# The first input block of a dense layer, made while the attention before it drains

## The chip, the cores and the metric

The kernel runs on one core of a Trainium2 chip. Its metric is the device time of one execution in microseconds (us), the median of several runs. An execution is TensorE (matmuls and transposes), VectorE and ScalarE (elementwise work, reductions, activations), GpSimd (elementwise work, powers) and SyncE (here only a queue that issues DMA transfers), each with its own instruction stream; they meet by semaphores.

## The reference

Two transformer layers act in turn on x of 16 batches, 256 rows and 512 features, in float32. The first is modulated by a condition:

```
gamma1, gamma2, scale1, scale2, shift1, shift2 = silu(cond) @ Wada.T + bada
x = x + attn(ln(x) * (scale1 + 1) + shift1) * gamma1     # 16 heads of 32, q and k normalised
h = gelu_tanh((ln(x) * (scale2 + 1) + shift2) @ Wfc1.T + bfc1)
x = x + (h @ Wfc2.T + bfc2) * gamma2                     # hidden width 2048
```

The second layer (rotary attention with one key head, gated dense layer, RMS norms with scales t @ tw1.T and t @ tw2.T) reads the result. It is not touched here.

## The kernel before, in words

Four stages follow one another, each a block in which every engine has its program and at whose end all engines meet: `attention_l0`, `mlp_l0`, `attention_l1`, `mlp_l1`. Each stage hands its result on through DRAM (`scratch["x1"]` from the first to the second). Float32 products are made from a high and a low part of each operand, in three matmuls (`split_products`, L97 to L99). Weights are loaded raw, rounded to the high part by ScalarE (`round`, L123) and reduced to the low part by VectorE (`rest`, L128), piece by piece (`ChunkWeights`).

The first attention takes one batch of 256 rows at a time, in a software pipeline over `b` from 0 to 16 (B = 16): in `body(b)` each engine does batch b's heads ("now"), the projections of b+1 ("front"), the normalisation of b+2 ("ahead") and the output projection of b-1 ("back"). The order on each engine is written out by hand in its `body`, and a waiting instruction holds all that stand behind it. So `body(14)` has no "ahead" any more, `body(15)` no "front", and `body(16)` is only the output projection of batch 15, the drain. TensorE's heads go: transposes of the probabilities (`transposes_p`, L727), `values` (L738, four heads in one), `scores` (L715), head transposes (`transposes_qk`, L702), `project_out` (L97 to L99 with `a_proj`). VectorE makes score maxima (L998), reciprocals (`denominators`, L1008), copies (`take_probs`, L1019), the bias of values (`take_v`, L966), low parts of the output (`output_low`, L1023) and the output bias (`add_bias`, L1031); GpSimd the divisions (`even`, L408) and the residual (`residual`, L414 and L417), for which SyncE loads gamma and x (`load_back`) and after which it stores.

The modulation vectors come from eight sections of weights. Three are done at the start. The other five (scale2, shift2, gamma2, tw1, tw2: numbers 3 to 7) are loaded in `body(15)` when the last value projection has been made, since they lie in the memory of the qkv weights. Each needs a product (`section_product`, L647), a copy of its rows (`take_rows`, L875), a fold (`section_fold`, L660 or L657) and a feature step (`by_feature`). Products and folds take four score banks of PSUM, and all five stand in the drain.

The dense layer takes blocks of two batches (512 rows), eight in all. A block has 16 chunks of the hidden width. Step s of a block: up-product of chunk s (12 matmuls into one of two PSUM banks), gelu and rounding of chunk s-1 on ScalarE, its low part on VectorE, down-product of chunk s-3 (12 matmuls). In steps 4 to 15 the next block is loaded, normalised and transposed beside it. The first block has no such cover: the stage opens with its load (four of 256 KB), statistics, root, normalisation, the load of 16 weight pieces on ScalarE's queue, the constants (b1, b2, the identity matrix) last on SyncE's, the rounding of three pieces, the transposes and the modulation; TensorE and ScalarE wait for the constants first. The other pieces are rounded in steps 0 to 5 of the first block, two or three in a step, ahead of that step's successor's gelu.

The parts quoted below are those that the change touches.

## Time and profile before

| | |
|---|---|
| median of 3 runs | 3126.01 us (3123.32 to 3126.7) |
| profiled execution | 3125.0 us, its span 3122.8 us |
| mean granted TensorE clock | 0.979 of full |
| busy: TensorE, VectorE, ScalarE, GpSimd | 95%, 43%, 42%, 28% of the span |
| first attention ends, dense layer begins | about 745.7 us |
| DMA | 185.39 MB, 59 GB/s over the span |

The profile is one execution on the chip. Spans are busy times of instructions; issuing a DMA does not count as busy. A granted clock of 1.00 is the full 2.4 GHz of TensorE, 0.50 is 1.2 GHz. A busy TensorE is not TensorE at its peak, as matmuls overlap. Lines such as L727 are those of the code above.

### The profile page before, as it was taken

How to read it: one execution, taken by the hardware profiler on the slowest of the kernel's cores; microseconds unless marked ns; L12 is line 12 of the kernel's file. 1: busy time of each engine (PE TensorE's matmuls, PEld its weight loads, DVE VectorE, ACT ScalarE, POOL GpSimd, SP SyncE). 2: the span in 40 equal slices, each digit the busy share in tenths (PEclk: the TensorE clock that was granted, in tenths of full speed). 3: DMA queues.
4: the chain of work that ended last, by engine and by line, in shares of the span. 5: the costliest groups of instructions: out<-in, count | busy, mean ns of one | idle time of the engine just before them, and what ended most of it. 6: DMA issues, size and time to landing. Idle time of an engine off the chain costs nothing. (4 is left out here: it accounts for less than half of the span.)

```text
span 3122.8 us, 45398 instructions
## 1 busy us (share of the span) xinstructions
PE 2970.6 (95%) x16020; PEld 2351.4 (75%) x16020; DVE 1342.9 (43%) x3634; ACT 1312.1 (42%) x3273; POOL 883.9 (28%) x744
## 2 busy tenths in 40 slices
PE   6899999996999999999599999699999999999999
PEld 4677777764787777787477777488887888888887
DVE  5777777764322222221366665343233332222222
ACT  4777777774322323222266666432222232111111
POOL 3788888872011111011255555200000000000000
PEclk9999999998999999999799999899999999999999
DMA  3011111125011110011211111411111141111111
GB/s 138 28 45 49 49 49 49 48 84 195 1 48 48 48 48 15 33 48 34 88 44 47 64 61 57 156 41 68 55 54 54 55 152 51 68 41 41 41 41 41
DMA packets 90847, 185.39 MB, mean 59 GB/s; under 512 B 10304, under 2 KB 12992, under 8 KB 88192
## 3 DMA queue, kind: packets, MB, share of 16 engines
q1 hardware_dynamic: 80544, 159.16, 14.9%
q10 hardware_dynamic: 10080, 23.34, 2.1%
q8 instruction: 130, 2.13, 0.3%
q14 instruction: 93, 0.76, 0.1%
HBM read 131.01 MB, written 51.45 MB: 58 GB/s over the span
## 5 line engine op out<-in xcount | busy, mean ns | idle before, releaser
L97 PE MATMUL m_psU<-m_hh,m_up_high 128*128 128x512 f32 x1024 | 409.7, 400 | 4.3 <-DVE m_hl L1456 4.3
L97 PE MATMUL m_psD<-m_down_high,m_uh 128*128 128x512 f32 x1024 | 405.6, 396 | 0.0
L98 PE MATMUL m_psU<-m_hl,m_up_high 128*128 128x512 f32 x1024 | 405.5, 396 | 0.0
L99 PE MATMUL m_psD<-m_down_high,m_ul 128*128 128x512 f32 x1024 | 405.4, 396 | 0.0
L99 PE MATMUL m_psU<-m_hh,m_up_low 128*128 128x512 f32 x1024 | 405.0, 396 | 0.0
L98 PE MATMUL m_psD<-m_down_low,m_uh 128*128 128x512 f32 x1024 | 405.0, 396 | 0.0
L2422 DVE TENSOR_TENSOR m_u<-m_psU,m_gate 128x512 f32<-128x512 f32 x128 | 88.6, 692 | 633.7 <-PE m_psU L99 633.6
L1351 ACT ACTIVATE m_act<-m_psU,m_b 128x512 f32<-128x512 f32 x128 | 88.0, 688 | 470.1 <-PE m_psU L99 470.0
L1460 DVE TENSOR_TENSOR m_ul<-m_act,m_uh 128x512 fp32r<-128x512 f32 x128 | 100.3, 784 | 381.0 <-ACT m_uh L1354 380.8
L510 ACT ACTIVATE a_prob<-a_prob,a_nmax 128x256 f32<-128x256 f32 x512 | 253.2, 498 | 25.9 <-DVE a_nmax L998 25.9
L408 POOL TENSOR_TENSOR a_prob<-a_prob,a_rd 128x512 f32<-128x512 f32 x208 | 232.9, 1138 | 107.4 <-DVE a_rd L1008 106.4
L2282 ACT ACTIVATE m_gate<-m_psG 128x512 f32<-128x512 f32 x128 | 76.6, 599 | 437.1 <-PE m_psG L99 437.1
L97 PE MATMUL a_psF<-a_qkv_high,a_hh 128*128 128x512 f32 (+1 forms) x640 | 244.9, 383 | 11.7 <-DVE a_qkv_low L128 6.5
L2287 ACT ACTIVATE m_uh<-m_u 128x512 fp32r<-128x512 f32 x128 | 81.0, 633 | 384.4 <-DVE m_u L2422 384.4
L97 PEld LDWEIGHTS m_psU<-m_hh,m_up_high 128*128 128x128 f32 x1024 | 192.7, 188 | 55.7 <-DVE m_hl L1456 10.3
L99 PE MATMUL a_psF<-a_qkv_high,a_hl 128*128 128x512 f32 (+1 forms) x640 | 231.9, 362 | 0.0
L98 PE MATMUL a_psF<-a_qkv_low,a_hh 128*128 128x512 f32 (+1 forms) x640 | 231.7, 362 | 0.0
L99 PEld LDWEIGHTS m_psU<-m_hh,m_up_low 128*128 128x128 f32 x1024 | 192.8, 188 | 47.1
L99 PEld LDWEIGHTS m_psD<-m_down_high,m_ul 128*128 128x128 f32 x1024 | 192.5, 188 | 47.1
L98 PEld LDWEIGHTS m_psD<-m_down_low,m_uh 128*128 128x128 f32 x1024 | 192.5, 188 | 46.3
L97 PEld LDWEIGHTS m_psD<-m_down_high,m_uh 128*128 128x128 f32 x1024 | 192.3, 188 | 46.5
L98 PEld LDWEIGHTS m_psU<-m_hl,m_up_high 128*128 128x128 f32 x1024 | 192.8, 188 | 45.0
(191 smaller groups left out, 5843.1 us busy)
## 6 DMA issues: line engine op xcount, KB each, us to landing
a_xin<-x SPq DMA_DIRECT2D x32, 512.0 KB, 4.6
a_xres<-x SPq DMA_DIRECT2D x64, 256.0 KB, 4.2
x<-a_y SPq DMA_DIRECT2D x64, 256.0 KB, 2.0
m_xin<-x SPq DMA_DIRECT2D x64, 256.0 KB, 5.0
m_xres<-x SPq DMA_DIRECT2D x64, 256.0 KB, 5.3
x<-m_y SPq DMA_DIRECT2D x64, 256.0 KB, 2.0
hidden<-m_h SPq DMA_DIRECT2D x8, 1024.0 KB, 5.0
x3h<-m_y SPq DMA_DIRECT2D x32, 256.0 KB, 2.2
```

The costliest lines, as they stand in the source:

```text
L97: eng.matmul(out, stat[0], mov[0], start=first, stop=False)
L98: eng.matmul(out, stat[0], mov[1], start=False, stop=False)
L99: return eng.matmul(out, stat[1], mov[0], start=False, stop=last)
L408: pool.tensor_tensor(p, p, rd[:, h % NP, :].unsqueeze(2).to_broadcast([P, TB, L]), ALU.mult)\
L510: ins = act.activation(prob[:, h % NP, qc, :], prob[:, h % NP, qc, :], ACT.Exp, scale=-1.0, bias=nmax[:, h % NP, qc:qc + 1], accum_out=den ...
L1351: act.activation(act32[:, j % 2, :], psU[j % 2][:, :], ACT.Gelu_apprx_tanh, bias=b1[:, j:j + 1]).then_inc(act_ready, 1)
L1460: dve.tensor_tensor(ul[:, j % 4, :], act32[:, j % 2, :], uh[:, j % 4, :].bitcast(F32), ALU.subtract).then_inc(ul_ready, 1)
L2282: act.activation(gate[:, j % 2, :], psG[:, :], ACT.Silu).then_inc(gate_ready, 1)
L2287: act.activation(uh[:, j % 4, :], u32[:, j % 2, :], ACT.Copy).then_inc(uh_ready, 1)
L2422: dve.tensor_tensor(u32[:, j % 2, :], psU[:, :], gate[:, j % 2, :], ALU.mult).then_inc(u32_ready, 1)
```

## The change

A class `DenseInput` takes over the dense layer's input steps, as they were, so that both stages can call them. Its large tiles (input, normalised input, the modulated block and its high and low parts, the up weights) get fixed addresses, and the first attention's tiles are put in another order, so that these addresses are those of attention tiles that are dead by the time: the input lies on the attention's input tile, the normalised block on its `xn` and `h32`, the modulated one on `hh`, `qk`, `hl` and `square`, the up weights on the attention's weights. The sections move to other parts of the qkv weights, and number 7 onto `unit`.

In `body(14)` SyncE loads the four tiles of the first block, ahead of batch 13's gamma and residual; VectorE makes the statistics and the four normalisations, GpSimd the roots. In `body(15)` SyncE loads b1, sections 3 and 4, the first three weight pieces, sections 5 and 6, then waits for the last head transposes and loads section 7; TensorE makes section 3's product between the values of heads 8 to 11 and the transposes of head 13, its fold and section 4's product ahead of those of head 15. In the drain TensorE makes the block's transposes (two ahead of the last values, two behind the first output projection), ScalarE the modulation and rounding and the roundings of three pieces, VectorE the low parts. The five sections now use two PSUM banks, one for products and one for folds; the other two are the transposes'. The dense layer's stage begins with the first block's step 0. Its pieces 3 to 15 are issued by SyncE, ahead of b2 and the identity matrix; TensorE waits for these two only at the next block's transposes.

```diff
+class DenseInput:
...
+    TT, T, NJ = 2 * TB, 2 * L, HID // P
...
+        self.xin = tile("xin", [P, self.TT, C])
+        self.xn = tile("xn", [P, self.TT, C])
+        self.h32 = tile("h32", [P, 2, self.T])
+        self.hh = tile("hh", [P, CC, self.T], F32R)
+        self.hl = tile("hl", [P, CC, self.T], F32R)
+        self.up = SplitTile(nc, None, "m0_up", self.NJ, C, at)
...
+        order = [("up", 0, 1), ("up", 1, 2), ("up", 2, 4), ("down", 0, 1), ("down", 1, 2), ("up", 4, 6), ("down", 2, 4), ("up", 6, 8),
+                 ("down", 4, 6), ("up", 8, 11), ("down", 6, 8), ("up", 11, 14), ("down", 8, 11), ("up", 14, 16), ("down", 11, 14),
+                 ("down", 14, 16)]
+        self.weights = ChunkWeights(sem, "w", {"up": self.up}, {"up": io["Wfc1T"], "down": io["Wfc2T"]}, order)
+    def load(self, sp, x, b, t):
+        wait(sp, self.xn_ready, (b - 1).count(self.TT, t + 1))
+        sp.dma_start(self.xin[:, t, :], x[bass.ds((b.value() * self.TT + t) * P, P), :]).then_inc(self.x_loaded[t], 16)
+    def roots(self, pool, b):
+        pool.wait_ge(self.var_ready, b.count(1, 1))
+        wait(pool, self.xn_ready, (b - 1).count(self.TT, self.TT))
+        pool.tensor_tensor(self.small["rstd"][:, :], self.small["var"][:, :], self.small["minus_half"][:, :], ALU.pow)\
+            .then_inc(self.rstd_ready, 1)
+    def statistics(self, dve, b, t):
+        TT = self.TT
+        dve.wait_ge(self.x_loaded[t], b.count(16, 16))
+        dve.bn_stats(self.stats[:, t, :], self.xin[:, t, :]).then_inc(self.stats_ready, 1)
+        dve.wait_ge(self.stats_ready, b.count(TT, t + 1))
+        wait(dve, self.xn_ready, (b - 1).count(TT, TT))
+        dve.memset(self.small["spacer"][:, :], 0.0)
+        dve.bn_aggr(self.mv[:, t, :], self.stats[:, t, :]).then_inc(self.mean_ready, 1)
+        if t == TT - 1:
+            dve.wait_ge(self.mean_ready, b.count(TT, TT))
+            wait(dve, self.rstd_ready, b.count(1, 0))
+            dve.tensor_scalar(self.small["var"][:, :], self.mv[:, :, 1], LN_EPS, None, ALU.add).then_inc(self.var_ready, 1)
+    def normalise(self, dve, b, t):
+        wait(dve, self.hT_ready, (b - 1).count(CC, CC))
+        dve.wait_ge(self.rstd_ready, b.count(1, 1))
+        dve.tensor_scalar(self.xn[:, t, :], self.xin[:, t, :], self.mv[:, t, 0:1], self.small["rstd"][:, t:t + 1], ALU.subtract, ALU.mult)\
+            .then_inc(self.xn_ready, 1)
+    def transposes(self, pe, ps, ident, b, c):
+        if c == 0:
+            pe.wait_ge(self.xn_ready, b.count(self.TT, self.TT))
+        wait(pe, self.h32_ready, b.count(CC, c - 1))
+        for t in range(self.TT):
+            last = pe.transpose(ps[:, t * P:(t + 1) * P], self.xn[:, t, c * P:(c + 1) * P], ident[:, :])
+        last.then_inc(self.hT_ready, 1)
+    def modulate(self, act, ps, b, c):
+        act.wait_ge(self.hT_ready, b.count(CC, c + 1))
+        wait(act, self.hl_ready, b.count(CC, c - 1))
+        for i in range(2):
+            ins = act.activation(self.h32[:, c % 2, i * L:(i + 1) * L], ps[:, i * L:(i + 1) * L], ACT.Identity,
+                                 bias=self.mod[:, 2 * b.value() + i, 1, c:c + 1], scale=self.mod[:, 2 * b.value() + i, 0, c:c + 1])
+        ins.then_inc(self.h32_ready, 1)
...
-        PRODUCT_BANK, FOLD_BANK = [0, 1, None, 0, 1, 0, 2, 3], [2, 3, None, 2, 3, 1, 0, 1]
+        PRODUCT_BANK, FOLD_BANK = [0, 1, None, 0, 0, 0, 0, 0], [2, 3, None, 1, 1, 1, 1, 1]
...
-                 enumerate([prob_base, prob_base + 4 * CC * C, pT_base] + [wqkv_base + 4 * CC * C * i for i in range(5)])]
+                 enumerate([prob_base, prob_base + 4 * CC * C, pT_base] + [wqkv_base + 4 * CC * C * i for i in (1, 2, 3, 5)] + [unit_base])]
...
+                    if b.value() == B - 2:
+                        sp.wait_ge(xn_ready, B * TB)
+                        for t in range(TB):
+                            sp.wait_ge(stored[t], 2 * 16)
+                        for t in range(dense.TT):
+                            dense.load(sp, scratch["x1"], At(0, 0), t)
                     if b.value() == B - 1:
                         sp.wait_ge(v_ready, B * TB)
-                        for i in range(EARLY, NM):
-                            load_section(i)
+                        sp.dma_start(dense.small["b1"][:, :], io["bfc1F"]).then_inc(dense.b1_loaded, 16)
+                        load_section(3)
+                        load_section(4)
+                        for n in range(3):
+                            dense.weights.load(sp, n)
+                        load_section(5)
+                        load_section(6)
+                        for t in range(TB):
+                            sp.wait_ge(unit_ready[t], B)
+                        sp.wait_ge(t_ready, B * NG)
+                        load_section(7)
...
+                    if b.value() == B - 2:
+                        dense.roots(pool, At(0, 0))
...
                         output_high(b - 1, 3)
+                    if b.value() == B:
+                        act.wait_ge(feat_ready, 5)
+                        act.wait_ge(v_ready, B * TB)
+                        for t in range(TB):
+                            act.wait_ge(unit_ready[t], B)
+                        for c in range(CC):
+                            dense.modulate(act, section_bank(2 + c % 2), At(0, 0), c)
+                            dense.high(act, At(0, 0), c)
+                        for n in range(3):
+                            dense.weights.round(act, n)
...
-                    if i == 5:
-                        pe.wait_ge(row_ready, 4)
-                    if i in (6, 7):
-                        pe.wait_ge(feat_ready, i - 2)
+                    if i > EARLY:
+                        pe.wait_ge(row_ready, i)
...
-                    if i == 7:
-                        pe.wait_ge(feat_ready, 6)
+                    if i > EARLY:
+                        pe.wait_ge(feat_ready, i)
...
+                    if front:
+                        project_k(b + 1, 0)
+                    if now:
+                        transposes_p(b, 0)
                     if b.value() == B:
-                        section_product(3)
-                        section_product(4)
-                    if front:
-                        project_k(b + 1, 0)
-                    if now:
-                        transposes_p(b, 0)
+                        dense.transposes(pe, section_bank(2), ident, At(0, 0), 0)
+                        dense.transposes(pe, section_bank(3), ident, At(0, 0), 1)
                     if back:
                         values(b - 1, 3)
                     if b.value() == B:
-                        section_fold(3)
+                        section_fold(4)
                         section_product(5)
...
                         project_out(b - 1, 0)
                     if b.value() == B:
-                        section_fold(4)
+                        dense.transposes(pe, section_bank(2), ident, At(0, 0), 2)
+                        dense.transposes(pe, section_bank(3), ident, At(0, 0), 3)
                         section_fold(5)
...
+                    if b.value() == B - 1:
+                        section_product(3)
                     if now:
                         transposes_p(b, 13)
                         transposes_p(b, 14)
+                    if b.value() == B - 1:
+                        section_fold(3)
+                        section_product(4)
+                    if now:
                         transposes_p(b, 15)
...
                     if b.value() == B:
-                        take_rows(3)
+                        by_feature(3)
...
+                    if b.value() == B - 2:
+                        dense.statistics(dve, At(0, 0), 0)
+                        dense.statistics(dve, At(0, 0), 1)
                     if later:
                         layer_norm(b + 2, 0)
                     if back:
                         output_low(b - 1, 3)
                     if b.value() == B:
-                        by_feature(3)
+                        by_feature(4)
                         take_rows(5)
-                        by_feature(4)
+                        dense.low(dve, At(0, 0), 0)
+                        dense.low(dve, At(0, 0), 1)
+                        by_feature(5)
+                        take_rows(6)
+                    if b.value() == B - 2:
+                        dense.statistics(dve, At(0, 0), 2)
+                        dense.statistics(dve, At(0, 0), 3)
                     if later:
                         layer_norm(b + 2, 1)
...
+                    if b.value() == B - 2:
+                        dve.wait_ge(hT_ready, 2 * B)
+                        dve.wait_ge(hh_ready, 2 * B)
+                        for t in range(dense.TT):
+                            dense.normalise(dve, At(0, 0), t)
                     if later:
                         normalise(b + 2, 1)
...
                     if back:
                         add_bias(b - 1, 0)
                     if b.value() == B:
-                        by_feature(5)
-                        take_rows(6)
+                        dense.low(dve, At(0, 0), 2)
+                        dense.low(dve, At(0, 0), 3)
+                        by_feature(6)
+                        take_rows(7)
                     if now:
                         denominators(b, 6)
                     if ahead:
...
                     if back:
                         add_bias(b - 1, 1)
                     if b.value() == B:
-                        by_feature(6)
-                        take_rows(7)
+                        dense.weights.rest(dve, 0)
                         by_feature(7)
+                        dense.weights.rest(dve, 1)
+                        dense.weights.rest(dve, 2)
                     if now:
                         denominators(b, 7)
                         even(b, 15)
+                    if b.value() == B - 1:
+                        take_rows(3)
...
-                for t in range(TT):
-                    load_front(At(0, 0), t)
-                for dst, src in [(b1[:, :], io["bfc1F"]), (b2[:, :], io["bfc2"].partition_broadcast(P)),
-                                 (ident[:, :], io["ident"])]:
+                for n in range(EARLY, len(weights.order)):
+                    weights.load(sp, n)
+                for dst, src in [(b2[:, :], io["bfc2"].partition_broadcast(P)), (ident[:, :], io["ident"])]:
                     sp.dma_start(dst, src).then_inc(consts_loaded, 16)
...
-                for n in range(len(order)):
-                    weights.load(act, n)
-                act.wait_ge(consts_loaded, 48)
+                act.wait_ge(dense.b1_loaded, 16)
...
-                for n in range(EARLY):
-                    weights.round(act, n)
-                for c in range(CC):
-                    modulate(At(0, 0), c)
...
-                pe.wait_ge(consts_loaded, 48)
...
-                for t in range(TT):
-                    statistics(At(0, 0), t)
-                for t in range(TT):
-                    normalise(At(0, 0), t)
-                weights.rest(dve, 0)
-                for c in range(CC):
-                    low_h(At(0, 0), c)
-                for n in range(1, EARLY):
...
```

## Rows read from the trace of the kernel before

**Rows 1.** Slices of 10 us; columns: busy us (instructions) by engine, granted clock, DMA share, GB/s

```profile
750.00:760.00 10.00, 0.31 (x2) 0.31 (x3) 4.70 (x14) 0.33 (x1) 1.02 (x1) 0.50 1.03 349
760.00:770.00 10.00, 8.47 (x30) 6.53 (x29) 4.68 (x7) 9.87 (x18) 0.00 (x0) 0.56 1.03 413
```

**Rows 2.** Waits, 690 to 800 us: engine, line, releaser; us in total, times, longest

```profile
PE m_psT L1397 <- DMA m_ident<-ident: 17.6, 1, 17.6
```

**Rows 3.** Timeline of ScalarE; columns: start us, length us, what, [idle before <-releaser]

```profile
745.66 1.35 ACTq L118 DMA_DIRECT2D m_up_raw<-Wfc1T  x3
...
761.67 1.00 ACT L1360 ACTIVATE m_h<-m_psT,mod 128x256 f32<-128x256 f32 x2
...
769.00 1.04 ACT L123 ACTIVATE m_up_high<-m_up_raw 128x1024 fp32r<-128x1024 f32 x1
770.07 1.28 ACT L1351 ACT_TABLE_LOAD   x1
771.36 0.69 ACT L1351 ACTIVATE m_act<-m_psU,m_b 128x512 f32<-128x512 f32 x1
```

**Rows 4.** Timeline of TensorE, dense layer's first up-chunks

```profile
765.07 0.78 PE L97 MATMUL m_psU<-m_hh,m_up_high 128*128 128x512 f32 x1
...
772.20 0.40 PE L99 MATMUL m_psU<-m_hh,m_up_low 128*128 128x512 f32 x1
...
775.33 0.47 PE L97 MATMUL m_psU<-m_hh,m_up_high 128*128 128x512 f32 x1
```

**Rows 5.** DMA issues between 689.0 and 689.5 us: KB each, us to landing

```profile
a_section<-WadaT SPq DMA_DIRECT2D x1, 1024.0 KB, 5.9
```

**Rows 6.** Timeline of VectorE, opening of the dense layer

```profile
749.07 0.69 DVE L1438 BATCH_NORM_STATS2 m_stats<-m_xin 128x6 f32<-128x512 f32 x1 [6.74 <-DMA m_xin<-x]
...
756.83 1.92 DVE L1451 TENSOR_SCALAR m_xn<-m_xin,m_mv,m_rstd 128x512 f32<-128x512 f32 x4 [1.20 <-POOL m_rstd L1323]
```

**Rows 7.** Timeline of VectorE, batch 14 of the first attention

```profile
654.51 0.42 DVE L1023 TENSOR_TENSOR a_oTl<-a_psF,a_oTh 128x256 fp32r<-128x256 f32 x1 [1.85 <-ACT a_oTh L523]
...
667.19 0.18 DVE L1008 RECIPROCAL a_rd<-a_den 128x4 f32<-128x4 f32 x1 [0.33 <-issue]
...
670.05 1.22 DVE L972 TENSOR_REDUCE a_ss<-a_square 128x32 f32<-128x1024 f32 x1 [0.69 <-ACT a_square L498]
...
671.40 0.68 DVE L966 TENSOR_TENSOR a_v<-a_psF,a_vbias 128x512 f32<-128x512 f32 x1
```

**Rows 8.** Timeline of TensorE, batch 14

```profile
672.19 1.07 PE L738 MATMUL a_psF<-a_pT,a_v 128*32 128x256 f32 x16 [0.45 <-DVE a_v L966]
```

**Rows 9.** Timeline of TensorE, batch 15 and the drain

```profile
703.57 0.60 PE L702 MATMUL a_psF<-a_ident,a_unit 128*128 128x128 f32 x4
...
721.19 0.66 PE L727 MATMUL a_psF<-a_ident,a_prob 128*128 128x128 f32 x4
...
723.23 1.92 PE L647 MATMUL a_psS<-a_section,a_silu 128*32 128x512 f32 x16
726.76 1.07 PE L738 MATMUL a_psF<-a_pT,a_v 128*32 128x256 f32 x16 [1.61 <-DVE a_pT L1019]
...
729.75 0.50 PE L97 MATMUL a_psF<-a_proj_high,a_oTh 128*128 128x512 f32 x1
...
735.35 0.51 PE L97 MATMUL a_psF<-a_proj_high,a_oTh 128*128 128x512 f32 x1
...
741.01 1.06 PE L660 MATMUL a_psS<-a_fold,a_rows 128*128 128x16 f32 x8 [0.81 <-DVE a_rows L875]
```

**Rows 10.** Timeline of GpSimd, last residuals of the first attention

```profile
720.82 1.27 POOL L414 TENSOR_TENSOR a_y<-a_y,a_gamma 128x512 f32<-128x512 f32 x1
...
739.21 1.27 POOL L414 TENSOR_TENSOR a_y<-a_y,a_gamma 128x512 f32<-128x512 f32 x1 [1.96 <-DVE a_y L1031]
```

**Rows 11.** Timeline of VectorE, the drain

```profile
738.43 0.69 DVE L1031 TENSOR_TENSOR a_y<-a_psF,a_pbias 128x512 f32<-128x512 f32 x1 [2.24 <-PE a_psF L99]
...
740.26 0.69 DVE L875 COPY a_rows<-a_psS 128x512 f32<-128x512 f32 x1 [0.80 <-PE a_psS L647]
```

More of the change, by code:

```diff
@@ L1205, in pb @@
             return ctx.enter_context(nc.psum_tensor("m0_" + name, shape, F32))
-        sem = ctx.enter_context(semaphores(nc, "m0"))
+        place = sb("place", [P, (dense.end - aligned(nc)) // 4])
         NJ = HID // P
@@ L1307, in body @@
                     for t in range(TT):
-                        if (b + 1).live(NB) and not (b + 1).first():
-                            load_front(b + 1, t)
-                over_blocks(body)
+                        if (b + 1).live(NB):
+                            dense.load(sp, scratch["x1"], b + 1, t)
+                over_blocks(body, 0)
                 for t in range(TT):
@@ L1381, in body @@
                                 weights.round(act, n)
-                        if s == NJ - 1 and (b + 1).live(NB) and not (b + 1).first():
+                        if s == NJ - 1 and (b + 1).live(NB):
                             for c in range(CC):
                                 modulate(b + 1, c)
-                over_blocks(body)
+                over_blocks(body, 0)
             @block.tensor
             def _(pe):
-                pe.wait_ge(consts_loaded, 48)
                 def transposes_h(b, c):
-                    if c == 0:
-                        pe.wait_ge(xn_ready, b.count(TT, TT))
-                    wait(pe, h32_ready, b.count(CC, c - 1))
-                    for t in range(TT):
-                        last = pe.transpose(psT[c % 2][:, t * P:(t + 1) * P], xn[:, t, c * P:(c + 1) * P], ident[:, :])
-                    last.then_inc(hT_ready, 1)
+                    pe.wait_ge(consts_loaded, 32)
+                    dense.transposes(pe, psT[c % 2], ident, b, c)
                 def up(b, j):
@@ L1489, in body @@
                                 weights.rest(dve, n)
-                        if not (b + 1).first():
-                            pieces(b + 1, s, statistics, STATS_AT)
-                            pieces(b + 1, s, normalise, NORM_AT)
-                        if s == NJ - 1 and (b + 1).live(NB) and not (b + 1).first():
+                        pieces(b + 1, s, statistics, STATS_AT)
+                        pieces(b + 1, s, normalise, NORM_AT)
+                        if s == NJ - 1 and (b + 1).live(NB):
                             for c in range(CC):
                                 low_h(b + 1, c)
-                over_blocks(body)
+                over_blocks(body, 0)
 def attention_l1(nc, io, scratch, mods):
@@ L2473, in two_layers @@
                 "mod1": [ctx.enter_context(nc.sbuf_tensor(f"mod1_{i}", [P, B, CC], F32)) for i in range(2)]}
-        attention_l0(nc, io, scratch, mods)
-        mlp_l0(nc, io, scratch, mods)
+        dense = DenseInput(nc, ctx, io, mods)
+        with semaphores(nc, "m0") as sem:
+            dense.place(nc, sem, io, aligned(nc))
+            attention_l0(nc, io, scratch, mods, dense)
+            mlp_l0(nc, io, scratch, mods, dense, sem)
         attention_l1(nc, io, scratch, mods)
```

148 lines of the change are left out of this document (69 added, 79 removed).

## The prediction

> **What bounds the kernel now.** I read the slices of ten microseconds first, then the waits, then the engines' timelines around the one slice that stands out. Nearly everywhere TensorE is the bound. The exception is the seam between the first attention and the first dense layer: in 750 to 760 us TensorE works 0.31 of 10 us while the DMA engines are full [rows 1], and its first instruction of the dense layer waits 17.6 us for the last constant of the start-up loads [rows 2]. The reader should see on ScalarE how that stage opens: its queue issues the weights at 745.66 (I call this T0, the start of the stage), its third rounding ends at 770.04, the table load follows at once and the first gelu starts at 771.36, that is T0+25.70 [rows 3]. TensorE's first up-product starts at 765.07, the 24th matmul (the end of up-chunk 1) at 772.20 and up-chunk 3 at 775.33, which is 3.97 us after the first gelu [rows 4]; from there on it runs without a gap. So the question is when the first gelu can start, counted from T0, and how far T0 moves.
>
> **The change part by part: the opening of the dense layer.** Input load, statistics, normalisation, transposes, modulation and three weight pieces leave it. What is left in front of the first gelu is: pieces 3, 4, 5 (256, 256 and 512 KB, now on SP's queue, the first thing it issues), their three roundings, the table load. Landing of this first 1 MB is not in the trace as such. A lone 1 MB section load on the same queue landed after 5.9 us [rows 5]; from below, 1.05 MB at the 413 GB/s of the full slice [rows 1] is 2.5 us with no latency at all. I take 5.5, near the load of the same kind. The earlier two roundings are done by then, the third takes 1.04 and the table load 1.28 [rows 3]: first gelu at T0+7.85. It saves 25.70 - 7.85 = 17.85 us. The chain from first gelu to up-chunk 3 (gelu, its rounding, two roundings of pieces, second gelu) is the same code, so up-chunk 3 starts at T0+11.8. Does something else come later? TensorE's two up-chunks in front need, even at half clock at first, 772.20 + 0.40 - 765.07 = 7.5 us [rows 4], ready at T0+7.7; up-chunk 2 can't start before the first gelu is done, T0+8.5. So the half clock after the pause is hidden. If piece 5 came as early as the lower bound, up-chunks 0 to 2 (7.7 + 2.8) would be the limit and up-chunk 3 would start at T0+10.5: 1.3 us better; at 5.9 it is 0.4 worse. The remaining 6.3 MB stream at 413 GB/s until about T0+21. ScalarE wants piece 9, the tightest, some 5.3 us after the first gelu, T0+13.2; it has landed at 5.5 + 2.36 MB / 413 GB/s = 11.2. The next block's input (1 MB) follows in the same queue, lands by T0+24 and is wanted at about T0+23; a late microsecond there delays VectorE only, whose low parts TensorE wants two steps later: nothing.
>
> The Trainium skill (ScalarE: Activation LUTs, What ACT_TABLE_LOAD costs) puts a change of table set at 1.28 us of load plus 1.38 us of drain. Here the load starts 0.03 us after the rounding ended and the gelu 0.01 us after the load [rows 3]: no drain is to be seen. By the page the first gelu would be 1.4 us later and the kernel at 3114 rather than 3113; I go by the row.
>
> **Batch 14.** Its queues gain work, though it has no batch 16 to prepare, whose place the new work takes. Statistics: four of 0.69 us [rows 6] and 0.2 each for what follows (an estimate). Two fit into VectorE's 1.85 us of waiting before 654.51 [rows 7]; the other two push the denominators behind them by about 1.3 us, which GpSimd's work on pairs 4, 5 still has to give, since TensorE asks for these some microseconds later. The four normalisations take 1.92 [rows 6] and stand ahead of the reciprocal at 667.19 [rows 7], which had 0.33 to wait: so denominators, one division, one copy and the first value bias come 1.6 us later; the reduction after them (670.05) had waited 0.69 for ScalarE, so the second value bias comes at 672.36 instead of 671.40 [rows 7]. TensorE's value product waits for just this one [rows 8], and TensorE has no slack until batch 15: +0.95 us, between 0 (it catches up) and 2.2 (nothing absorbed). GpSimd's root of four takes 1 us between two divisions whose second waits for those denominators: nothing. SP's four input loads (1.8 us of issue) stand ahead of batch 13's gamma and residual, wanted 30 us later: nothing.
>
> **Batch 15.** SP now waits for the last head transposes (703.57 [rows 9]) before section 7, and batch 14's gamma and residual are behind it: another 1.75 MB, landed by about 713, wanted by GpSimd at 720.82 [rows 10]. 8 us of cover: nothing. The 1 MB of weight pieces lies between sections wanted after 724.
>
> **The drain.** Times below are without the 0.95. A section's product is eight matmuls, about 1.0 us (16 in 1.92); a fold 1.06; four transposes 0.66, so eight some 1.1 [rows 9]; a row copy 0.69 [rows 11]. Section 3's product now follows the values at 721.2, ends at 722.25; VectorE copies its rows ahead of copying head 12 (done 723.7), whose bank head 14's transposes wait for. TensorE: transposes of 14 to 724.3, fold 3 to 725.25, product 4 to 726.25, head 15 to 726.8, two dense transposes to 727.8. VectorE copies section 4's rows to 727.0 and head 14 to 727.7. So the last values start at 727.8 rather than 726.76, and after fold 4 and product 5 the first output projection at 730.8 rather than 729.75 [rows 9]: +1.05. Behind it two more dense transposes (1.0) take the place of fold 4 (0.95): the second projection starts 1.15 late, at 736.5 instead of 735.35 [rows 9]. ScalarE's modulation and rounding (four times 1.0 + 0.6 [rows 3]) run from the fourth feature, about 730.2, to 737.6, with two waits for transposes, and its three roundings to 739.7: beside that. VectorE is the pinch: its last bias addition stood at 738.43, before section 7's row copy at 740.26 [rows 11]; now it stands behind it. That copy comes with product 7, 1.15 late, at 741.4, the addition at 742.05: +3.6. The reason is not its work but its place in the order. GpSimd's last residual waits for this addition [rows 10], the last store for that, and T0 for the store. The low parts of three pieces (2.6 us) and the last feature end beside these. So T0 moves by 3.6, between 1.15 (only TensorE's own delay) and 6 (each of the three semaphore steps that I took at 0.1 us is worse, or ScalarE's chain enters).
>
> **Sum.** 17.85 - 0.95 - 3.6 = 13.3 us. On the profiled execution's 3125.0 (span 3122.8 and 2.2 around it) that gives 3111.7; the median of the runs, 3126.0, is 1.0 above that execution, so I say 3113. Best ends: 13.3 + 1.3 + 2.45 + 0.95 = 18 us; worst ends: 13.3 - 0.4 - 2.4 - 1.25 = 9.2. Its own range: 3108 to 3117.
>
> **Rivals.** (1) The drain grows more than I see. Every section from 4 on now waits for the row copy before it and every fold for the feature before it, on two banks instead of four, and VectorE's order mixes these with ScalarE's results. If each of four sections costs an exposed round of product, copy and fold (about 2.7 us), T0 moves by some 10 and the gain is 13.3 + 3.6 - 10 = 7: 3119. For it: VectorE already idles between such steps; against: the two projections of 2.9 us each lie between and cover two of the rounds.
> (2) The first pieces land late. Before, the stage's first loads (1 MB of input and 1 MB of weights on two queues) fed the same moment; if the first 1 MB came at T0+10, the gain were 8.8 and the time 3117. For it: the 5.9 us are one load; against: the DMA engines are empty when it is issued, and 1 MB at the 349 GB/s of the slower slice [rows 1] is 3.0 us, which leaves 2.9 for latency already. A slow stream costs nothing behind that: below 320 GB/s piece 9 comes after ScalarE wants it, but the gelu behind it has two microseconds before TensorE asks for it.
> (3) Slower: the half clock stays. TensorE starts block 0 at the 1.2 GHz level (0.56 mean in 760 to 770 [rows 1]), and with pauses for gelu it might not rise. Price: at full clock the pitch is (775.33 - 772.20) / 13 = 0.24 us [rows 4], at half clock 0.48; 13.3 / 0.24 = 55 matmuls, a little over two of the block's sixteen steps of 24, eat the gain, and the whole block (384) would cost 92 us and end at 3205. For it: TensorE enters the block after a pause, as it did. Against: the 24 opening matmuls took 7.5 us where full clock takes 5.8, so the level rose within them, and the same 24 stand ahead of the first pause now. The Trainium skill has such a case (TensorE: Matmul & The Clock Gate, A second HAM failure mode: psum-queue depth-cycling): short pauses between groups of matmuls let the clock swing. Here the pauses would be about 1 us behind 7 us of work.
> (4) Nothing of it: the opening waits for something that the trace hides behind the ident load (TensorE's code, the stage's barrier). If up-chunk 0 started 9 us into the stage, the gain would be under 6 us: no difference, 3120.
>
> **How the numbers follow.** Forecast 0.78, rivals (1) and (2) 0.13 together, (3) 0.04, (4) 0.05. About 0.2%, 6.3 us, is what a measurement can tell from no change. All of the forecast and four fifths of (1) and (2) are faster: 0.88; the rest of these and (4): 0.08; (3): 0.04. The range, 3106 to 3119, takes in the bounds and part of (1) and (2).
>
> **What would show it.** Right: up-products start within 0.5 us of T0, the first gelu at T0+7 to 8.5, T0 near 750, the second add_bias of batch 15 behind section 7's row copy, the value product of batch 14 a microsecond later. Wrong: T0 beyond 754, TensorE at the lower clock beyond the second up-chunk, waits on pieces 6 and later, or GpSimd's residual of batch 14 waiting for a load.

## The result: 36 us faster, not 13

The kernel after takes 3089.06 us (median of four runs, 3086.79 to 3096.11), the kernel before 3125.03 beside it: ratio 0.9889, 95% interval 0.9877 to 0.9901. That is faster, as forecast, but 24 us below the 3113 of the forecast and outside its range (3106 to 3119). The profiled execution took 3087.79 (span 3086.0).

**The seam came out nearly as computed.** The wait of 17.6 us [rows 2] is gone; what is left of the pause is 6.82 us ahead of up-chunk 0 and 1.91 ahead of up-chunk 2 (the brackets in the second fence below). The slices that answer to [rows 1] no longer show an idle TensorE:

```profile
750.00:760.00 10.00, 8.09 (x26) 6.12 (x26) 2.52 (x3) 4.71 (x6) 0.00 (x0) 0.77 0.89 296
760.00:770.00 10.00, 9.87 (x44) 7.85 (x43) 9.17 (x9) 9.90 (x13) 0.00 (x0) 1.00 1.02 417
```

Timeline of TensorE after, answering to [rows 4, 8, 9]: the value product of batch 14, the two projections of the drain, the start of up-chunk 0, its end and the start of up-chunk 1, up-chunks 2 and 3.

```profile
671.88 1.07 PE L866 MATMUL a_psF<-a_pT,a_v 128*32 128x256 f32 x16 [1.22 <-DVE a_v L1101]
...
730.36 0.50 PE L97 MATMUL a_psF<-a_proj_high,a_oTh 128*128 128x512 f32 x1
...
736.03 0.50 PE L97 MATMUL a_psF<-a_proj_high,a_oTh 128*128 128x512 f32 x1
...
749.60 0.77 PE L97 MATMUL m_psU<-m_hh,m_up_high 128*128 128x512 f32 x1 [6.82 <-PEq L54]
...
754.43 0.52 PE L99 MATMUL m_psU<-m_hh,m_up_low 128*128 128x512 f32 x1
754.79 0.40 PE L97 MATMUL m_psU<-m_hh,m_up_high 128*128 128x512 f32 x1
...
759.62 0.47 PE L97 MATMUL m_psU<-m_hh,m_up_high 128*128 128x512 f32 x1 [1.91 <-ACT m_act L1478]
...
762.76 0.47 PE L97 MATMUL m_psU<-m_hh,m_up_high 128*128 128x512 f32 x1
```

Timeline of ScalarE after, answering to [rows 3]: the third rounding, the table load and the first gelu.

```profile
756.42 1.06 ACT L123 ACTIVATE m_up_high<-m_up_raw 128x1024 fp32r<-128x1024 f32 x1 [2.88 <-DMA m_up_raw<-Wfc1T]
757.50 1.28 ACT L1478 ACT_TABLE_LOAD   x1
758.79 0.69 ACT L1478 ACTIVATE m_act<-m_psU,m_b 128x512 f32<-128x512 f32 x1
```

Timeline of VectorE after, answering to [rows 7, 11]: normalisation and second value bias of batch 14, then the drain.

```profile
665.56 1.92 DVE L223 TENSOR_SCALAR m_xn<-m_xin,m_mv,m_rstd 128x512 f32<-128x512 f32 x4
...
671.10 0.68 DVE L1101 TENSOR_TENSOR a_v<-a_psF,a_vbias 128x512 f32<-128x512 f32 x1
...
740.96 0.69 DVE L1010 COPY a_rows<-a_psS 128x512 f32<-128x512 f32 x1 [0.80 <-PE a_psS L775]
741.57 0.68 DVE L1166 TENSOR_TENSOR a_y<-a_psF,a_pbias 128x512 f32<-128x512 f32 x1
742.17 0.68 DVE L128 TENSOR_TENSOR m_up_low<-m_up_raw,m_up_high 128x512 fp32r<-128x512 f32 x1
...
742.95 3.77 DVE L128 TENSOR_TENSOR m_up_low<-m_up_raw,m_up_high 128x512 fp32r<-128x512 f32 x2
```

Timeline of GpSimd in the drain, the last product and sum of the residual, before and then after:

```profile
739.21 1.27 POOL L414 TENSOR_TENSOR a_y<-a_y,a_gamma 128x512 f32<-128x512 f32 x1 [1.96 <-DVE a_y L1031]
740.62 1.27 POOL L417 TENSOR_TENSOR a_y<-a_y,a_xres 128x512 f32<-128x512 f32 x1
```

```profile
742.33 1.64 POOL L531 TENSOR_TENSOR a_y<-a_y,a_gamma 128x512 f32<-128x512 f32 x1 [1.42 <-DVE a_y L1166]
744.11 1.52 POOL L534 TENSOR_TENSOR a_y<-a_y,a_xres 128x512 f32<-128x512 f32 x1
```

Timeline of SyncE's queue after: the stores of batches 12 and 13, T0, and the first stores of dense blocks 0, 1, 2 and 7.

```profile
644.66 3.01 SPq L416 DMA_DIRECT2D x<-a_y  x2
...
685.77 2.97 SPq L416 DMA_DIRECT2D x<-a_y  x2
...
749.42 0.83 SPq L118 DMA_DIRECT2D m_down_raw<-Wfc2T  x2
...
856.93 0.32 SPq L1426 DMA_DIRECT2D x<-m_y  x1
...
947.11 0.32 SPq L1426 DMA_DIRECT2D x<-m_y  x1
...
1037.27 0.32 SPq L1426 DMA_DIRECT2D x<-m_y  x1
...
1476.91 0.32 SPq L1426 DMA_DIRECT2D x<-m_y  x1
```

The same queue before:

```profile
645.97 3.01 SPq L316 DMA_DIRECT2D x<-a_y  x2
686.08 2.97 SPq L316 DMA_DIRECT2D x<-a_y  x2
...
871.77 0.32 SPq L1291 DMA_DIRECT2D x<-m_y  x1
...
964.27 0.32 SPq L1291 DMA_DIRECT2D x<-m_y  x1
...
1056.87 0.32 SPq L1291 DMA_DIRECT2D x<-m_y  x1
...
1508.30 0.32 SPq L1291 DMA_DIRECT2D x<-m_y  x1
```

**The rest came from where the change does nothing by intention.** Read the stores of dense blocks 1 and 2 in each fence: a dense block took 92.60 us (1056.87 - 964.27) and takes 90.16, in the steady state, far behind the seam. The distance between the stores of successive blocks is called the *period* below. The spans differ by 36.8 us. Cut at markers that both kernels have, the savings are: the start up to the store of batch 12, 1.3; from there to the first store of dense block 0, 13.5; to that of block 7, 16.6 (seven periods, 2.36 each); the second attention, 4.8; what is left, 0.6. Eight blocks at 2.36 us make 18.9 us, well above the 11 that the 13.5 leave for the seam once block 0 has its share. The reader sees it by the duration of one matmul, with the clock at its upper level in both: groups of instructions between 900 and 1300 us, before and then after; the last column but one is the mean in ns.

```profile
L99 PE MATMUL m_psD<-m_down_high,m_ul 128*128 128x512 f32 x279 | 110.5, 396 | 0.0
...
L98 PE MATMUL m_psU<-m_hl,m_up_high 128*128 128x512 f32 x276 | 109.1, 395 | 0.0
```

```profile
L99 PE MATMUL m_psD<-m_down_high,m_ul 128*128 128x512 f32 x284 | 110.6, 389 | 0.0
...
L98 PE MATMUL m_psU<-m_hl,m_up_high 128*128 128x512 f32 x282 | 109.9, 390 | 0.0
```

And the same stretch of 500 us as one window (granted clock third from the end, 1.00), before and after: equal time busy, but 2157 matmuls and transposes in one and 2218 in the other.

```profile
850.00:1350.00 500.00, 496.36 (x2157) 396.92 (x2156) 128.91 (x225) 147.35 (x239) 70.61 (x53) 1.00 0.13 43
```

```profile
850.00:1350.00 500.00, 496.79 (x2218) 408.08 (x2217) 131.91 (x235) 147.98 (x238) 71.56 (x54) 1.00 0.14 45
```

Below, *pitch* is the mean distance of successive starts of these matmuls in the timeline, over all products of a layer where nothing else is said: 233.6 ns before, 227.1 after.

### The profile page after: what moved, and what is told of

The parts are those of the page before. It is cut to its first block and busy times, and to the rows that moved or that the text cites. A ratio compares the mean times of both kernels' runs of the same rounds, so it can differ in the third digit from the quotient of the medians.

```text
span 3086.0 us, 45426 instructions
## 1 busy us (share of the span) xinstructions
PE 2946.7 (95%) x16020; PEld 2347.3 (76%) x16020; DVE 1350.1 (44%) x3634; ACT 1311.7 (43%) x3273; POOL 885.2 (29%) x744
```

## Experiments

The code of the steady dense block is the same; what differs is where its tiles lie. Each product has two operands: the one that the trace's LDWEIGHTS instruction loads is called stationary below, the one that the MATMUL behind it reads moving. First theory: an operand that starts 32 bytes past a multiple of 64 slows the product. Before, hh, hl, uh and ul start so, since minus_half's 32 bytes stand ahead of them; after, they don't. The rival is that the tiles' places relative to each other count. Four kernels:

**b_pad32**, 3123.69 us, ratio 0.9997 [0.9985, 1.0008]:

```
         minus_half = sb("minus_half", [P, TT])
+        pad = sb("pad", [P, 8])
         xn = sb("xn", [P, TT, C])
```

> The kernel before, with 32 unused bytes put between minus_half and xn of the first dense layer, so that xn, h32, hh, hl, act32, uh, ul and y start at a multiple of 64 bytes instead of 32 past one; order and distance of the tiles stay those of before. Address theory (a matmul runs 6 to 7 ns longer while one of its operands starts 32 bytes off a multiple of 64): the start-to-start pitch of the first dense layer's products falls from 233.7 to about 227 ns, its block period from 92.5 to about 90.2 us, and the whole by 3072 x 6 to 7 ns, 18 to 21 us: ratio 0.993 to 0.994. Layout theory (what counts is that the tiles lie elsewhere, the up matrix above hh and hl): pitch 233 to 234 ns, ratio 1.000. Theory of chance (the pitch of 227 ns belongs to that one profile): the same as layout. The seam theory (all 36 us are gained at the seam between the stages): ratio 1.000.

**b_half**, one run, 3121.14 us: as b_pad32, and `+ pad2 = sb("pad2", [P, 8])` ahead of act32.

> As b_pad32, with another 32 unused bytes between hl and act32: hh and hl (the moving operand of the up-products) start at a multiple of 64 bytes, uh and ul (the stationary operand of the down-products) 32 past one. If both operands count, up-products run at about 227 ns and down-products at 233 to 234; if only the moving operand counts, both kinds at 227; if only the stationary one, both at 233 to 234, as only hh and hl differ from before. Time: half of the gain of b_pad32 in the first case, about 9 us. Layout theory: 233 to 234 everywhere.

**a_shift32**, two runs, median 3093.69, ratio 0.9906 [0.988, 0.9931]: `("pad", 8)` put first in the list of `DenseInput.small`.

> The kernel after, with 32 unused bytes ahead of all tiles of the stages: every distance stays, but all tiles of the first dense layer and of both attentions now start 32 bytes past a multiple of 64, and hh, hl, uh and ul of the second dense layer, which were 32 past one, at a multiple of 64 (its weights 32 past one). Address theory: the first dense layer goes back to a pitch of 233 to 234 ns or more (both operands of every product are off), 18 to 21 us longer or more; the attentions' products get slower too, if they are bound by TensorE; the second dense layer stays near 233 ns, since its weights are off instead. Layout theory: no change, pitch 227 in the first dense layer and 233 in the second, ratio to the kernel before 0.989.

**a_m1pad**, 3080.09 us, ratio 0.9865 [0.9846, 0.9884]:

```
 # mlp_l1
         minus_half = sb("minus_half", [P, TT])
+        pad = sb("pad", [P, 8])
         xn = sb("xn", [P, TT, C])
```

> The kernel after, with 32 unused bytes between minus_half and xn of the second dense layer, so that its hh, hl, uh and ul start at a multiple of 64 bytes as its weights do. Address theory: its 4608 products get 6 to 7 ns shorter, 28 to 32 us in all, about 3059 us, ratio to the kernel before 0.978 to 0.980; its period of 67.20 us falls by about 1.8 us. Layout theory: ratio 0.989 as the kernel after.

The address theory fell. With every operand at a multiple of 64, b_pad32 stays at a pitch of 232.6 (block period 92.2 us); b_half (one run) comes to 231.8 in its up- and 233.6 in its down-products (92.26 us); with every one 32 past, a_shift32 stays at 227.1 (90.18 us). In a_m1pad the second dense layer's period falls from 67.20 to 66.45 us, where 1.8 were expected. What a_shift32 keeps and the others change is the *distance* between the tiles of a product. Taken modulo 512, stationary against moving, the traces at hand line up: 0 in the kernel after's first dense layer (227.1) and in the first attention's qkv products in both kernels (227 to 229); 96 before (233.6); 128 in b_pad32 (232.6), in b_half's up-products and in the first attention's projections (230 to 233); 160 in b_half's down-products (233.6); 32 in the second dense layer (233.3); 64 in a_m1pad (230.8). So a second theory: a product runs fast when its operands start a multiple of 512 bytes apart. In the change this is so by accident: hh, hl and up are laid out in one piece without small tiles between them, and minus_half and b1 went to the front.

**b_m0_mod512**, 3106.0 us, ratio 0.9935 [0.992, 0.995]:

```
-        b1 = sb("b1", [P, NJ])
         b2 = sb("b2", [P, C])
         ident = sb("ident", [P, P])
-        minus_half = sb("minus_half", [P, TT])
...
         y = sb("y", [P, TT, C])
+        b1 = sb("b1", [P, NJ])
+        minus_half = sb("minus_half", [P, TT])
```

> The kernel before, with b1 (64 bytes a partition) and minus_half (32 with its rounding) of the first dense layer put behind y instead of ahead of xn; nothing else. In the kernel before hh lies 162400 bytes above the high half of up, which is 96 past a multiple of 512, and uh 117344 above down, also 96 past one; with the two tiles moved both distances are multiples of 512, as they are in the kernel after. Distance theory (a product is 6 to 7 ns slower when the starts of its stationary and its moving operand are not a multiple of 512 bytes apart): the pitch of the first dense layer's products falls from 233.6 to about 227 ns, its period from 92.5 to about 90.2 us, the whole by 8 x 2.3, about 18 us: 3106 to 3109 us, ratio 0.994. Rival (something else of the kernel after makes its products fast, such as up lying above hh instead of below, or the code around them): pitch 232 to 234 ns, ratio 0.999 to 1.000.

**a_down96**, 3104.33 us, ratio 0.9935 [0.9918, 0.9953]: `+ pad = sb("pad", [P, 24])` ahead of act32 in `mlp_l0`.

> The kernel after, with 96 unused bytes between ident and act32 of the first dense layer: uh and ul lie 96 bytes past a multiple of 512 from down, as in the kernel before; hh, hl and up stay. Distance theory: down-products back at a pitch of 233 to 234 ns, up-products still at 227; half of the way back, 1536 x 6.5 ns, 9 to 10 us longer than the kernel after, about 3098 us, ratio 0.991 to 0.992. If only the distance of hh to up counts, ratio 0.989 and 227 ns for both. Rival (position or code, not the distance): 227 ns for both, ratio 0.989.

**a_m1_mod512**, 3064.98 us, ratio 0.9805 [0.9789, 0.9821]: `minus_half` of `mlp_l1` moved from ahead of xn to behind ul.

> The kernel after, with minus_half of the second dense layer put behind ul instead of ahead of xn, so that its hh, hl, uh and ul lie a multiple of 512 bytes from its gate, up and down instead of 32 past one. Distance theory: its pitch falls from 233.3 to about 227 ns, its period from 67.20 to 65.3 us; 4608 x 6.5 ns, 28 to 31 us, so 3058 to 3062 us, ratio 0.978 to 0.980. Theory that only a multiple of 64 counts: period 66.45 us as in a_m1pad, about 3078 us. Rival (no effect of distance): 67.20 us.

All three came out for the distance. In b_m0_mod512 two small tiles of the old kernel change place and 20.7 us go, the period is 90.2 us. Groups between 900 and 1300 us, first b_m0_mod512:

```profile
L99 PE MATMUL m_psD<-m_down_high,m_ul 128*128 128x512 f32 x284 | 110.5, 389 | 0.0
...
L98 PE MATMUL m_psU<-m_hl,m_up_high 128*128 128x512 f32 x283 | 110.3, 390 | 0.0
```

then a_down96, where the down-products alone are slow again (pitch 234.1, up 228.2; period 91.65):

```profile
L99 PE MATMUL m_psD<-m_down_high,m_ul 128*128 128x512 f32 x278 | 110.1, 396 | 0.0
...
L98 PE MATMUL m_psU<-m_hl,m_up_high 128*128 128x512 f32 x278 | 108.4, 390 | 0.0
```

The period makes 8 x 1.47, 12 us, a little over the 9 to 10 expected; the medians, from different sets of runs, differ by 15. In a_m1_mod512 the period is 65.28 us, as expected, and from the second attention's last pair of stores to the end it takes 1098.0 us (3063.5 - 1965.52) instead of 1127.1 (3086.0 - 1958.88), 29.1 less. The whole gained only 24 on the median after, below the 28 to 31 expected, and this profile entered the second dense layer 6.6 us later. The second dense layer between 2650 and 2980 us, after, then a_m1_mod512:

```profile
L99 PE MATMUL m_psD<-m_down_high,m_ul 128*128 128x512 f32 x158 | 62.5, 396 | 0.0
```

```profile
L99 PE MATMUL m_psD<-m_down_high,m_ul 128*128 128x512 f32 x163 | 63.4, 389 | 0.0
```

Is it 512?

**a_m1_d256**, one run, 3057.14 us: `+ pad = sb("pad", [P, 56])` behind minus_half in `mlp_l1`.

> The kernel after, with 224 unused bytes between minus_half and xn of the second dense layer, so that hh, hl, uh and ul lie 256 bytes past a multiple of 512 from its weights (a distance of 0 gave 226.7 ns, 32 gave 233.3, 64 gave 230.8). If the distance counts modulo 256: period 65.3 us and 227 ns, about 3065 us. If modulo 512: more than 66 us, 230 to 234 ns.

**a_three**, one run, 3097.66 us: pads of 48 words ahead of act32 in `mlp_l0`, 32 ahead of xn and 16 ahead of gate in `mlp_l1`.

> The kernel after with three other distances: uh 192 bytes past a multiple of 512 from down in the first dense layer; in the second, hh 160 past one from gate and up, uh 224 past one from down. Known so far, pitch by distance: 0 and 256: 226.7 ns; 32: 233.3; 64: 230.8; 96: 233.6 to 234.1; 128: about 232.4. Theory that only multiples of 256 are free: 230 to 234 ns for all three, the period of the first dense layer near 91.6 us as in a_down96, that of the second between 66.4 and 67.2; some 10 us longer than the kernel after if the second stays at 67.2. Within it, if the price goes by the largest power of two in the distance: about 231 ns at 192 as at 64, 233 to 234 at 160 and 224 as at 32 and 96. Rival (each multiple of 64 above 128 is free again, or the price falls towards 256): 227 to 229 ns at 192 or 224.

It is 256: a_m1_d256 has the period of a_m1_mod512, 65.28 us, and the same 226.7 ns. Of a_three, distance 192 gives 229.1, 160 and 224 together 233.9 (period 67.36). So 192 came out as the rival had it: it costs 2.4 ns, less than the 4 of 64. The price goes neither by the largest power of two alone nor by the gap to the next multiple of 256, and not by the distance alone either. The 230.8 of a_m1pad is a mean: its gate- and up-products run at 230 and 229 ns, its down-products, at the same distance of 64, at 233, no faster than at 32. The groups of a_m1pad between 2650 and 2980 us:

```profile
L99 PE MATMUL m_psD<-m_down_high,m_ul 128*128 128x512 f32 x160 | 63.3, 395 | 0.0
...
L97 PE MATMUL m_psU<-m_hh,m_up_high 128*128 128x512 f32 x160 | 62.1, 388 | 0.0
```

What the runs settle is that a multiple of 256 is the fastest; what sets the price of the other distances stays open.

**a_seam**, two runs, median 3089.05, ratio 0.9882 [0.9861, 0.9903], tests the two places where the seam fell short:

```
+                    if back:
+                        add_bias(b - 1, 1)
                     if b.value() == B:
                         by_feature(6)
                         take_rows(7)
...
-                for n in range(EARLY, len(weights.order)):
+                for n in range(EARLY, len(weights.order), 2):
                     weights.load(sp, n)
...
+                for n in range(EARLY + 1, len(weights.order), 2):
+                    weights.load(act, n)
```

> The kernel after with two changes at the seam and no tile moved. On VectorE the second add_bias of the last batch goes ahead of section 7's row copy and the step before it; and the first dense layer's pieces 4, 6, 8 and so on are issued by ScalarE instead of SyncE, so that two queues load. Theory of the seam: the second add_bias starts at about 739.8 instead of 741.57 us, the end of the attention (its distance from the last add_bias of batch 14) comes about 1.4 us earlier, bound by GpSimd's first pair of products; piece 5 lands some 1.5 us earlier, the first gelu starts at 7.6 to 8.0 us after the seam instead of 9.37; 2.5 to 3 us in all, about 3086 us. Rival: the loads are bound by memory and not by the queue, the first gelu stays at 9.2 to 9.5 us, and only 1.4 us are gained; or the moved row copy now ends last and nothing is.

Timeline of VectorE in a_seam, then of ScalarE's issue and first gelu, then of TensorE's second projection:

```profile
743.70 0.68 DVE L1166 TENSOR_TENSOR a_y<-a_psF,a_pbias 128x512 f32<-128x512 f32 x1
...
744.96 0.69 DVE L1010 COPY a_rows<-a_psS 128x512 f32<-128x512 f32 x1 [0.45 <-PE a_psS L775]
```

```profile
751.58 3.16 ACTq L118 DMA_DIRECT2D m_down_raw<-Wfc2T  x6
...
760.05 0.69 ACT L1480 ACTIVATE m_act<-m_psU,m_b 128x512 f32<-128x512 f32 x1
```

```profile
740.03 0.50 PE L97 MATMUL a_psF<-a_proj_high,a_oTh 128*128 128x512 f32 x1
```

From the second projection to T0 it is 11.55 us (751.58 - 740.03) where the kernel after has 13.39: the place in VectorE's order cost 1.84, more than the 1.4 expected. From T0 to the first gelu it is 8.47 instead of 9.37: two queues move more in the first eight microseconds from T0 (330 against 248 GB/s), and win 0.9, short of the 1.4 to 1.8 expected. The seven profiles with the opening of the kernel after have 8.79 to 9.95 us there, so 8.47 (and 8.26 in a_all) is below all of them, but what it wins is no larger than their spread. The seam is 2.7 us shorter, as the theory had it, but the whole time doesn't show it: 3089.05 is the kernel after's time. This profile reached the second projection 4.0 us later (740.03 against 736.03): 2.2 of these are there at batch 12's store (646.84), and batch 15 took 1.8 longer, with TensorE at the 1.2 GHz level for 13.7 us of it instead of 10.2.

**a_all**, median of five runs, 3057.45 us, ratio 0.9782 [0.9766, 0.9798]: the edits of a_seam and a_m1_mod512, `den` and `rd` moved behind `oTl`, and the four normalisations at `b.value() == B - 1` instead of `B - 2`.

> The kernel after with what the runs so far point to: the edits of a_seam; minus_half of the second dense layer behind ul as in a_m1_mod512; in the first attention den and rd (128 bytes together) behind oTl, so that oTh and oTl lie a multiple of 512 bytes from proj instead of 128 past one; and the four normalisations of the dense layer's first block in the last batch's round instead of the one before it. Distance theory: m1 at 226.7 ns and 65.28 us, as in a_m1_mod512; the projections of the first attention at 227 to 228 ns instead of 231 to 233, 24 in a batch, so 0.1 us of its 40.94 us if TensorE sets the pace, 1.6 us in all; batch 14 back from 41.11 to 40.1 us; the seam about 2.7 us shorter as in a_seam. Sum from 3065 us: 3059 to 3061 us, ratio 0.978 to 0.980. Rival: the normalisations cost the same in the last batch, where they stand ahead of the drain, and the attention's batches are set by another engine: 3062 to 3063 us.

It beats both kernels, 31.6 us below the one after. Its SyncE queue:

```profile
644.57 3.02 SPq L416 DMA_DIRECT2D x<-a_y  x2
684.63 2.97 SPq L416 DMA_DIRECT2D x<-a_y  x2
```

Batch 14, the distance of these two stores, is back at 40.06 us (after: 41.11), other batches take 40.86 instead of 40.94. The projections' pitch is 229.1 instead of 232.3, short of the 227 to 228 expected. Whether the normalisations cost their microsecond in batch 15 instead, as the rival had it, is not settled: from batch 13's store to batch 14's it takes 38.92 us here, and 37.45 to 38.79 in the seven profiles that have none there and the same 10.2 us at the 1.2 GHz level. The forecast was about 2 us too high, within what the starts of two runs differ by.

## Why the prediction was wrong

**The step that failed is the sum.** "17.85 - 0.95 - 3.6 = 13.3 us" holds the opening, batch 14 and the drain, and nothing for the dense layer behind it: up-chunk 3 runs on "without a gap", and with that its pitch was taken to stay. The change also moved each operand of 3072 matmuls, and that is worth 3072 x (233.6 - 227.1) = 20 us by the pitch, 18.9 by the periods. This term stood at nothing, and no reason was given for it. b_m0_mod512 shows that this part needs nothing else of the change, a_down96 takes some of it away again inside the change. "Best ends" of 18 us could not hold it, since the tiles' places were no term. The clue stood in the trace of before: matmuls of one shape with four pitches, 228 in qkv, 232 in the projections, 233.3 and 233.6 in the dense layers, all at full clock. I read pitch only to price the half clock, 0.24 in rival (3), and never asked why it wasn't the same everywhere.

**Batch 14** (from batch 12's store to batch 13's): 40.11 to 41.11 us, so +1.00 where +0.95 was said, and for the reason given. The second value bias stands behind the normalisations, and TensorE's value product waits 1.22 us for it; with the normalisations a batch later the microsecond is gone from this batch (a_all).

**The drain**: less the 1.31 us by which this run was ahead and the 1.0 of batch 14, T0 moved from 745.66 to 749.42 by 4.07; said 3.6. The second add_bias did fall behind section 7's row copy, 740.96 and 741.57. By the same reckoning it started 3.45 later than before (738.43), close to the 3.6 said, and a_seam shows that this order is the price, 1.84 of it. The other 0.62 us was put at nothing: the prediction let the low parts of three pieces "end beside" GpSimd's last residual, but beside them GpSimd's product and sum took 1.64 and 1.52 us instead of 1.27 each, and the store and T0 wait for GpSimd. The low parts got longer too, 3.77 us for the second and third piece where one alone takes 0.68; they end at 746.72, ahead of T0. That the two engines slow each other is read from such times alone: in a_seam the first low part starts 0.7 us after GpSimd's last product, which takes 1.26, while the sum beside the other low parts takes 1.52 again. From the second projection to T0 it is 10.31 us before and 13.39 after, and within 0.03 of these in every other profile with the same order. The agreement further up is luck in part: the first projection, 730.36 - 729.75, moved 0.92 by the same reckoning (said 1.05), the second 0.99 (1.15), but batch 15 ahead of them takes 36.2 to 40.3 us from profile to profile, with TensorE at the 1.2 GHz level for 3.4 us in the shortest and 13.7 in the longest. Rival (1) stayed away.

**The opening**: up-chunk 0 started at T0+0.18, the first gelu at T0+9.37 and not 7.85, up-chunk 3 at T0+13.34 and not 11.8. So 16.3 were saved of 17.85. The mis-sized term is the landing of the first 1 MB: 5.5 us taken, 7.0 measured (756.42 - 749.42), beyond the 5.9 that I gave as the end. That is rival (2) at a third of its price, 1.5 of 4.5 us. The half clock of rival (3) ended with the first chunk: the starts are 0.43 us apart up to 754.43 and 0.23 from 754.79, and the granted clock is 0.77 in 750 to 760, 1.00 in the slice behind, in spite of the pause of 1.91 us ahead of up-chunk 2. The Trainium skill's case (TensorE: Matmul & The Clock Gate, A second HAM failure mode: psum-queue depth-cycling) did not come about here. The Trainium skill's drain behind a table load (ScalarE: Activation LUTs, What ACT_TABLE_LOAD costs) is again not to be seen: the load ends at 758.78, the gelu starts at 758.79.

**In all**: seam 16.3 - 4.07 - 1.0 = 11.3 (said 13.3), distances 18.9 (said nothing), and 6.6 of the 36.8 us between the profiles lie elsewhere: 1.3 in the start, 4.8 in the second attention and some 0.6 behind it. Most of the attention's part is scatter. Its code is the same, and from the dense layer's last pair of stores to its own last pair it takes 476.3 to 480.5 us in the nine profiles of kernels made from the one after and 478.7 to 481.5 in the four of the others; the two profiles compared here, 476.7 and 481.5, stand near the far ends. Its length goes with the granted clock and not with the kernel: all five profiles with at most 35.6 us of it at the 1.2 GHz level take 476.3 to 478.7, b_pad32 among them, and all eight with at least 37.2 take 479.4 to 481.5, a_shift32 among them; after has 33.7, before 40.2. Whether the change has any part in this no run tells. By the runs, the kernel after against b_m0_mod512 leaves 0.0046 of the time, 14 us, for the seam, with some 6 us of uncertainty.

## What to carry to other kernels

When a change moves tiles, list for each product the distance between the starts of its two operands, and what it was: small helper tiles ahead of the large ones, 96 bytes in one layer and 32 in another, cost this kernel some 19 us and 29 us, and moving them is an edit of one or two lines. When the same form of instruction has several mean durations in one trace at the same clock, find out why before taking its duration as a constant. A waiting engine's order of work is a term of its own: one addition behind one row copy cost 1.8 us. And work that ends "beside" another engine's is not free for that: look whether the same instruction takes longer there.

## What the runs showed of the hardware

Pitch of a 128x512 float32 matmul of three-part products at full clock, by the distance of stationary and moving tile modulo 256 bytes, as means over the products of a layer: 0: 226.7 to 227.1 ns; 32: 233.3; 64: 230.8 (229 to 233 by product); 96: 233.6 to 234.1; 128: 231.8 to 232.6; 160: 233.6; 192: 229.1; 160 and 224 mixed: 233.9. At the granted 2.4 GHz, 226.7 ns are 544 cycles and 233.3 are 560. It counts for the up-products, where the activations move, as for the down-products, where the weights do. All of it is for float32 products of this one form; no other type or width was run. a_shift32 shows that the distance counts and not the address, at least for a shift by 32. Why it does so (whether the next weights' load and the moving reads get into each other's way) is not shown by any run here.
